# Routing and three feed-forward trees: two stages become one, chunk by chunk

## The diff under test

The functions of the two stages become one. Only chunk 0 is routed ahead; then the tiles run chunk by chunk with q, k and v in a row (24 tiles a chunk), and the steps of the next chunk's routing stand at fixed tiles of each engine's list. The weights of all three trees are split into high and low parts before, in tiles of their own. Routing tiles are single where they were double, the hidden tiles have three PSUM banks for five, and several buffers lie in memory that is free by then. SyncE's list begins with the first tree's weights and the second biases, and the inverse is stored and loaded among the first loads of choices. Of the engines' lists the diff shows the new ones.

```diff
+PROJECT_AT, ADD_AT, REFINE_AT, TURN_AT, NODES_AT, COMPARE_AT, SELECT_AT = 1, 2, 4, 7, 10, 11, 15
...
-def add_projected(nc, m, g, hand, gather, ins):
-
-
-    norm = Norm(m, g["x"], 2)
-    AHEAD = 4
+def route_trees(nc, m, g, hand, gather, ins):
+
+
+    norm = Norm(m, g["x"])
     NN = TREES * NODES
...
+    NH, NT_, NM, NP = 4, 3, 3, 3
+    HALF_HID = HID // 2
+    LAG = 3
+    PER = FF * HID
+    TILES = NCH * PER
+    att = m.sb("att", [P, 2, CH])
+    xnT = m.sb("xnT", [P, CH])
...
+    x_hi, x_lo = m.sb("x_hi", [P, 2, CH], F32R), m.sb("x_lo", [P, 2, CH], F32R)
+    wp = [[[m.sb(f"w{f}{k + 1}{part}", [P, LEAVES * LW], F32R) for part in ("hi", "lo")] for k in range(2)] for f in range(FF)]
+    hid_hi = [m.sb(f"hid_hi{i}", [P, CH], F32R) for i in range(NH)]
+    hid_lo = [m.sb(f"hid_lo{i}", [P, CH], F32R) for i in range(NH)]
+    chosen = [m.sb(f"chosen{i}", [P, HALF_HID, CH], BF16) for i in range(NM)]
+
+    raw = [g["w_raw"][:, i, :].bitcast(F32) for i in range(2)]
+    hid = [raw[0][:, 0:CH], raw[0][:, CH:2 * CH], raw[1][:, 0:CH]]
...
+    psH = [m.ps(f"psH{i}", [P, CH]) for i in range(NP)]
+    psO = [m.ps(f"psO{i}", [P, CH]) for i in range(2)]
+    psV = m.ps("psV", [P, CH])
+    bankA, bankB = m.ps("bankA", [P, CH]), m.ps("bankB", [P, CH])
+    psY = bankA[:, :].rearrange("p (t d) -> p t d", t=TPC)
+    psN = bankA[:, 0:TPC * NN].rearrange("p (t n) -> p t n", t=TPC)
+    psL = bankB[:, 0:CH // 2].bitcast(BF16)
...
+            def load_chosen(d):
+                if d >= NM:
+
+                    sp.wait_ge(hid_ready, (d - NM + 1) * HALF_HID)
+                k, f, i = d // (2 * FF), d // 2 % FF, d % 2 * HALF_HID
+                if d % (2 * FF) == 0:
+                    store_sel(k)
+                    sp.wait_ge(sel_stored[k], 16)
+                for side in range(2):
+                    src = bass.AP(g["sel_dram"].tensor, (f * LEAVES + 2 * i + side) * (B * T) + k * CH, [[0, LW], [2 * B * T, HALF_HID], [1, CH]])
+                    sp.dma_start(chosen[d % NM][side * LW:(side + 1) * LW, :, :], src).then_inc(chosen_loaded[d % NM], 16)
 
             hand.wait_heads(sp, B - 1)
-            gather.load_den(sp, B - 1)
-            gather.load_num(sp, B - 1)
             load_weights(0)
-            gather.store_inverse(sp, B - 1)
             sp.wait_ge(b2_cleared, 1)
             for i, name in enumerate("qkv"):
                 for r in (i * LEAVES, SELROW + i * LEAVES):
                     sp.dma_start(b2f[r:r + LEAVES, i, :], ins[f"L0_ffn_{name}_b2"]).then_inc(b2_loaded, 16)
-            gather.load_inverse(sp, B - 1)
-            load_weights(1)
-            load_weights(2)
+            gather.load_den(sp, B - 1)
+            gather.load_num(sp, B - 1)
             with nc.allow_non_contiguous_dma(reason="columns of biases, once"):
                 for f, nm in enumerate("qkv"):
                     sp.dma_start(g["b1"][:, f, :], ins[f"L0_ffn_{nm}_b1"].rearrange("(m l) h -> (l h) m", l=2)).then_inc(columns_loaded, 16)
                 for i, name in enumerate(["L1_ffn_mu_r", "L1_ffn_mu_k"]):
                     sp.dma_start(g["mu"][:, i:i + 1], ins[name].rearrange("(d o) -> d o", o=1)).then_inc(columns_loaded, 16)
-            for c in range(NCH):
-                store_sel(c)
+            load_weights(1)
+            load_chosen(0)
+            load_chosen(1)
+            gather.store_inverse(sp, B - 1)
+            load_chosen(2)
+            gather.load_inverse(sp, B - 1)
+            load_weights(2)
+            for d in range(3, 2 * FF * NCH):
+                load_chosen(d)
...
+            pool.memset(b2f, 0.0).then_inc(b2_cleared, 1)
+            divide(0)
+            split_weights(0, 0)
+            low_part(0)
+            split_weights(0, 1)
+            split_second_bias()
+            divide(1)
+            for f in range(1, FF):
+                for k in range(2):
+                    split_weights(f, k)
+            for c in range(1, NCH):
+                low_part(c)
+                if c + 1 < NCH:
+                    divide(c + 1)
...
+            compare(0)
+            descend(0)
+            dve.wait_ge(columns_loaded, 16 * (FF + 2))
+            for n in range(TILES + 1):
+                c, at = n // PER + 1, n % PER
+                if c < NCH:
+                    if at == ADD_AT:
                         add(c)
+                    if at == REFINE_AT:
+                        norm.refine(dve, c)
+                    if at == COMPARE_AT:
+                        compare(c)
+                    if at == COMPARE_AT + 1:
+                        descend(c)
+                if n < TILES:
+                    choose(n)
+                if n >= 1:
+                    low(n - 1)
...
+            norm.apply(act, 0)
+            turned(0)
+            selected(0)
+            for n in range(TILES):
+                c, at = n // PER + 1, n % PER
+                if c < NCH:
+                    if at == ADD_AT + 1:
+                        norm.take_root(act, c)
+                    if at == REFINE_AT + 1:
+                        norm.apply(act, c)
+                    if at == TURN_AT + 1:
+                        turned(c)
+                    if at == SELECT_AT + 1:
+                        selected(c)
+                act.wait_ge(hid_ready, n + 1)
+                if n >= NH:
+
+                    act.wait_ge(used, n - NH + 1)
+                act.activation(hid_hi[n % NH][:, :], hid[n % NT_], ACT.Relu).then_inc(hi_ready, 1)
+                o, i = n // HID - 1, n % HID
+                if o >= 0 and i == LAG + 1:
+                    take(o)
+                if o >= 0 and o % FF == FF - 1 and i == LAG + 3:
+                    keep(o // FF)
...
+            project(0)
+            turn(0)
+            nodes(0)
+            select(0)
             for n in range(TILES + LAG):
                 if n < TILES:
                     hidden(n)
                 if n >= LAG:
                     output(n - LAG)
+                o, i = n // HID - 1, n % HID
+                if o >= 0 and o % FF == FF - 1 and i == LAG + 2 and n < TILES:
+                    turn_values(o // FF)
+                c, at = n // PER + 1, n % PER
+                if c < NCH:
+                    if at == PROJECT_AT:
+                        project(c)
+                    if at == TURN_AT:
+                        turn(c)
+                    if at == NODES_AT:
+                        nodes(c)
+                    if at == SELECT_AT:
+                        select(c)
+            turn_values(NCH - 1)
...
-            with ExitStack() as two:
-                m2 = Mem(nc, two, "two")
-                g["x_hi"], g["x_lo"] = m2.sb("x_hi", [P, B * T], F32R), m2.sb("x_lo", [P, B * T], F32R)
-                g["wp"] = [[m2.sb(f"w{k + 1}{part}", [P, LEAVES * LW], F32R) for part in ("hi", "lo")] for k in range(2)]
-                phase("route", add_projected, hand, gather, ins)
-                phase("trees", trees)
+            phase("trees", route_trees, hand, gather, ins)
```

More of the change, by code:

```diff
@@ L1227, in add_projected @@
     limit = m.sb("limit", [P, NN])
-    bits = m.sb("bits", [P, 2, TPC, NN, 2], BF16)
+    bits = m.sb("bits", [P, TPC, NN, 2], BF16)
     way = [m.sb(f"way{d}", [P, TPC * TREES, 2 ** (d + 1)], BF16) for d in range(1, DEPTH - 1)]
[L1230 to L1234, removed]
@@ new lines, in route_trees @@
+    chosen = [m.sb(f"chosen{i}", [P, HALF_HID, CH], BF16) for i in range(NM)]
+    raw = [g["w_raw"][:, i, :].bitcast(F32) for i in range(2)]
+    hid = [raw[0][:, 0:CH], raw[0][:, CH:2 * CH], raw[1][:, 0:CH]]
+    early = g["v_tok"][:, :, :].rearrange("p t d -> p (t d)")
+    b2f, b2d = (early[:, i * FF * D:(i + 1) * FF * D].rearrange("p (f d) -> p f d", f=FF) for i in range(2))
+    b2s = early[:, 2 * FF * D:4 * FF * D].bitcast(BF16)[:, 0:PARTS * FF * D].rearrange("p (a f d) -> p a f d", a=PARTS, f=FF)
@@ L1242, in add_projected, with where @@
     w_loaded, sel_stored, columns_loaded = g["w_loaded"], g["sel_stored"], g["columns_loaded"]
-    w_hi, b2_cleared, b2_loaded = m.sem("w_hi"), m.sem("b2_cleared"), m.sem("b2_loaded")
+    w_hi, w_lo, b2_cleared, b2_loaded = m.sem("w_hi"), m.sem("w_lo"), m.sem("b2_cleared"), m.sem("b2_loaded")
     b2_high, b2_low, b2p_done = m.sem("b2_high"), m.sem("b2_low"), m.sem("b2p_done")
-    def first_weights(k):
-        return g["w1"][:, 0, :] if k == 0 else g["w2"][:, 0, :, :].rearrange("p m o -> p (m o)")
+    hidden_done, hid_ready, hi_ready, lo_ready = m.sem("hidden_done"), m.sem("hid_ready"), m.sem("hi_ready"), m.sem("lo_ready")
+    used, out_taken = m.sem("used"), m.sem("out_taken")
+    chosen_loaded = [m.sem(f"chosen_loaded{i}") for i in range(NM)]
+    v_turned, v_taken = m.sem("v_turned"), m.sem("v_taken")
+    def where(n):
+        return n // PER, n // HID % FF, n % HID
     with nc.Block() as block:
@@ L1284, in divide, with split_weights @@
             def divide(c):
[L1285 to L1288 removed]
+                if c >= 2:
+                    pool.wait_ge(projected, c - 1)
```

(158 more changed lines are left out.)

122 lines of the change are left out of this document (16 added, 106 removed).

## The computation

```python
def _fff(x, node_w, node_b, w1, b1, w2, b2):   # one tree; three of them: q, k, v
    ...
    for _ in range(DEPTH):                      # DEPTH = 4
        pw = node_w[cur]
        score = jnp.einsum('nd,nd->n', xf, pw) + node_b[cur]
        cur = 2 * cur + 1 + (score >= 0).astype(jnp.int32)
    leaf = cur - N_NODES
    sel = jax.nn.one_hot(leaf, N_LEAVES, dtype=xf.dtype)          # 16 leaves
    hidden_all = jax.nn.relu(jnp.einsum('nd,ldh->lnh', xf, w1) + b1[:, None, :])
    hidden = hidden_all * sel.T[:, :, None]
    out = jnp.einsum('lnh,lho->no', hidden, w2) + sel @ b2
    ...
q, k, v = (_fff(x, ...) for each tree)
attn = jax.nn.softmax(jnp.einsum('bqd,bkd->bqk', q, k) * scale, axis=-1)
...
x = x + _L0_attn_ref(_layernorm(x), ...)
x = x + _L0_ffn_ref(_layernorm(x), ...)          # the trees and the attention over them
x = x + _L1_attn_ref(_layernorm(x), ...)
x = x + _L1_ffn_ref(_layernorm(x), ...)
```

## Where the time went without the edit

| what | us |
|---|---|
| median of 3 runs (lowest, highest) | 1755.63 (1755.18, 1757.66) |
| the profiled execution: its time, its span | 1758.26, 1756.3 |
| first addition of "route" starts on VectorE | 490.05 |
| first and last gated tile of "trees" start on VectorE (192 tiles) | 554.3, 830.7 |
| TensorE and VectorE busy from 600 to 640 | 40.00, 38.01 |
| granted clock of TensorE, 530 to 540 and 600 to 640 | 0.50, 1.00 |
| one tile's gating and low part, VectorE: period without a wait | 1.26 |
| one chunk's addition and statistics, VectorE (516.20 to 518.26) | 2.1 |
| one chunk's comparisons and descent, VectorE (520.39 to 522.17) | 1.8 |
| one refinement of the inverse deviation, VectorE (495.04 to 495.99) | 0.95 |
| eight normalised rows on ScalarE (496.11 to 499.30) | 3.19 |
| SyncE's queue: the third tree's weights (506.57 to 510.68) | 4.1 |
| SyncE's queue: inverse stored (1.19), wait for it (0.6), loaded (0.52) | 2.3 |
| DMA issues: leaf choice stored, and gated rows landing | 1.6, 7.3 |

### Its profile

One profiled execution on the slowest core, in us unless ns is written; L12 is line 12 of the kernel. 1 busy time (PEld: TensorE's weight loads), 2 busy tenths in 40 slices (PEclk: granted clock), 3 DMA queues, 4 the chain that ended last, 5 costly groups with the idle time before them and its releaser, 6 DMA issues. The chain is left out here.

```text
span 1756.3 us, 47346 instructions
## 1 busy us (share of the span) xinstructions
PE 1582.5 (90%) x18858; PEld 1007.6 (57%) x18858; DVE 1473.9 (84%) x2120; ACT 1260.3 (72%) x2523; POOL 810.2 (46%) x1480
## 2 busy tenths in 40 slices
PE   5699899899966999999899569999999999999965
PEld 3366666666665878877688324444444444444444
DVE  7688889898676999988676779999999999999834
ACT  6488778787843445444565748898888988889855
POOL 6488888888944010000340334444444444444445
PEclk9699999999966999999999869999999999999978
DMA  7522232323264756666000351111211121112031
GB/s 249 212 87 87 90 93 88 96 90 97 62 139 64 95 90 92 94 89 63 1 1 0 148 194 51 60 53 57 70 53 59 52 72 55 54 60 63 24 77 48
DMA packets 119828, 141.86 MB, mean 81 GB/s; under 512 B 22205, under 2 KB 80698, under 8 KB 119610
## 3 DMA queue, kind: packets, MB, share of 16 engines
q1 hardware_dynamic: 119178, 138.78, 31.6%
q10 hardware_dynamic: 432, 0.07, 0.0%
HBM read 92.70 MB, written 44.98 MB: 78 GB/s over the span
## 5 line engine op out<-in xcount | busy, mean ns | idle before, releaser
L952 DVE TENSOR_REDUCE heads_mx<-heads_psM 128x1 f32<-128x1024 f32 x512 | 602.5, 1220 | 39.7 <-PE heads_psM L1044 23.5
L1023 ACT ACTIVATE heads_probs<-heads_psS 128x512 f32<-128x512 f32 x1024 | 546.4, 601 | 75.0 <-PE heads_psS L1067 69.0
L647 DVE TENSOR_REDUCE heads_mx<-heads_psM 128x1 f32<-128x1024 f32 (+7 forms) x512 | 356.6, 752 | 57.2 <-PE heads_psM L778 43.4
L731 ACT ACTIVATE heads_probs<-heads_psS 128x512 f32<-128x512 f32 x576 | 310.2, 604 | 82.9 <-PE heads_psS L743 77.8
L690 POOL TENSOR_TENSOR heads_probs<-heads_probs,one_ebias 128x512 f32<-128x512 f32 (+2 forms) x320 | 314.4, 999 | 60.9 <-ACT heads_probs L731 54.3
L992 POOL TENSOR_TENSOR heads_masked<-heads_probs,g_tri 128x128 f32<-128x128 f32 x512 | 226.1, 456 | 232.1 <-ACT heads_probs L1023 232.1
L1044 PE MATMUL heads_psM<-three_kS,three_qS 48*128 48x512 bf16 x1024 | 229.6, 393 | 10.5 <-DVE heads_mx L952 6.7
L1067 PE MATMUL heads_psS<-three_qS,three_kS 50*128 50x512 bf16 x1024 | 237.1, 389 | 0.3 <-ACT heads_probs L1023 0.3
L1597 ACT ACTIVATE trees_hid_hi<-trees_hid 128x512 fp32r<-128x512 f32 x192 | 121.7, 634 | 152.0 <-DVE trees_hid L1618 151.2
L804 PE MATMUL heads_psS<-one_qS,one_kS 50*128 50x512 bf16 (+3 forms) x768 | 151.2, 338 | 28.0 <-DMA one_qS<-heads_mrow 26.3
L1618 DVE SCALAR_TENSOR_TENSOR trees_hid<-trees_psH,g_b,trees_chosen 128x512 f32<-128x512 f32 x192 | 143.9, 750 | 31.1 <-DMA trees_chosen<-leaf_choice 13.3
(11 more groups left out here) (273 smaller groups left out, 3153.4 us busy)
## 6 DMA issues: line engine op xcount, KB each, us to landing
trees_chosen<-leaf_choice SPq DMA_DIRECT2D x96, 256.0 KB, 7.3
head_outputs<-g_small SPq DMA_DIRECT2D x128, 128.0 KB
one_qS<-q_parts SPq DMA_DIRECT2D x128, 96.0 KB
one_kS<-k_parts SPq DMA_DIRECT2D x128, 96.0 KB
three_qS<-q_parts SPq DMA_DIRECT2D x128, 96.0 KB
three_kS<-k_parts SPq DMA_DIRECT2D x128, 96.0 KB
q_parts<-g_w SPq DMA_DIRECT2D x8, 768.0 KB, 4.1
k_parts<-g_w SPq DMA_DIRECT2D x8, 768.0 KB, 6.0
```

Of the source, the lines that this page charges most:

```text
L647: last = dve.tensor_reduce(mx[:, p, qb:qb + 1], psM[(n * NM + i) % 2][:, at:at + w], AXX, ALU.max, negate=True)
L731: act.activation(probs[n % 2][:, slot * CH:(slot + 1) * CH], ring.bank(i)[:, :], ACT.Exp).then_inc(slot_taken, 1)
L952: dve.tensor_reduce(mx[:, n % 2, k:k + 1], psM[k % 2][:, :], AXX, ALU.max, negate=True).then_inc(max_taken, 1)
L1023: act.activation(probs[n % 2][:, kb, h * CH:(h + 1) * CH], ring.bank(i)[:, :], ACT.Exp).then_inc(slot_taken, 1)
```

## Timing with the edit

New time over old: 1.0077, so slower.

| | before | after |
|---|---|---|
| median, us (runs) | 1757.04 (6) | 1771.19 (6) |
| the profiled execution's span, us | 1756.3 | 1770.1 |
| first gated tile starts, us | 554.27 | 518.70 |
| last gated tile starts, us | 830.73 | 843.68 |
| the loop between them, us | 276.5 | 325.0 |

The ratio after to before is 1.0077, with a 95% interval of 1.0061 to 1.0092: slower by some 13.5 us. The trees start 35.6 us earlier and take 48.5 us longer; the difference, 12.9 us, is nearly all of the 13.8 us between the two spans.

What follows compares the result with a forecast made beforehand. TensorE was taken to set the pace of the trees, at 37.2 us a chunk before stalls. From 1755.6 us, 35 saved ahead of the loop and 28 added in it gave 1748.6, say 1748 us, range 1732 to 1768.

Steps and rivals of the forecast that it cites:

- The first gated tile comes 35 us earlier: Ahead of the trees: the first tile waits only for chunk 0's routing and SyncE's queue, starting near 519, 35 us earlier.
- TensorE spends an estimated 2.5 us a chunk on routing: In the loop: routing takes TensorE 5.05 us a chunk at half clock, an estimated 2.5 us at full clock.
- VectorE's 35.1 us a chunk: In the loop: about 4.9 us routing beside 24 tiles at 1.26 us; TensorE still sets the chunk at 37.2 us.
- In-order blocks: In the loop: VectorE's addition and statistics (2.1 us) and ScalarE's normalised rows (1.6 us) stall tiles 1.1 us a chunk.
- Two microseconds for weights still arriving: In the loop: 2 us for weights still arriving, on top of 303 us for the eight chunks.
- The named way to a slower end: In the loop: blocks stop engines in turn or a choice lands late; 41.5 us a chunk, kernel 1770 us; slower 0.28.

## Looking back

### Why the prediction was wrong

It forecast 1748 us, faster; the change measures 1771.19 us, slower by a factor of 1.0077 (1.0061 to 1.0092). The main cause is one wait in TensorE's list that the forecast did not have. Once a chunk TensorE turns the last chunk's value rows, the third tree's outputs (`turn_values`), at tile 5, and there it stands for ScalarE's copy of them: 12.6 us over six chunks, up to 2.1 us each, and after three of these waits its granted clock fell, which cost an estimated 5.2 us more. With only that turn moved to tile 13 (and ScalarE's copy of its result from tile 6 to 14) the kernel took 1756.54 us, the same as the kernel before (0.9993, 0.9976 to 1.0011).

Point by point:

- *The first gated tile comes 35 us earlier, near 519, by chunk 0's routing and the order of SyncE's list.* The number came out, in part by luck: 554.27 became 518.70, but two terms were off and cancelled: SyncE's list ended at 505.3 and not at 509.5, and from the store of the choice to the gated tile it took 13.4 us (505.31 to 518.70) and not 8.9. The six variants of the kernel started their first tile between 513.2 and 521.9.
- *TensorE spends an estimated 2.5 us a chunk on routing in the loop.* A little low: the rows of the loop give 3.1 us (18.4 us over six chunks). The forecast halved the 5.05 us that the route stage before spends on a chunk, as if that stage ran at half clock throughout; its granted clock was 0.50 from 520 to 540 but 0.64 from 510 to 520 and 0.61 on average from 486 to 545, and 0.61 of 5.05 us is 3.1.
- *VectorE's 35.1 us a chunk fit under TensorE's 37.2.* This held. With the turn of the value rows moved, a chunk takes 38.53 us, of which TensorE is busy 37.6 and VectorE 36.1.
- *In-order blocks stall the tiles for 1.1 us a chunk, so a chunk takes 38.3 us.* This is the step that failed. Chunks 1 to 6 took 40.84 us; six of them at 2.5 us over the forecast make 15 us of the 20 us by which the loop exceeded the sum of its terms. The term of 1.1 us measured about 3.2: 2.3 us a chunk of TensorE's time are idle and an estimated 0.9 go to the lower clock; with the 34.6 us of the tiles as before and 3.1 of routing they add up to 40.9. With the turn moved, 0.9 us a chunk stay idle (5.37 over six), near the estimate. The estimate took the blocks as short stalls of the tiles and left out the place in TensorE's own list where it waits for the slower engines: the turn needs ScalarE's copy, the copy stands behind the high part of tile 4, and that stands behind VectorE's addition, statistics and refinement for the next chunk, 3.0 us put ahead of that tile. In the kernel before, the turn stands at the same place with none of these blocks ahead of it, and TensorE's waits for this copy were 0.7 us in all. With VectorE's blocks moved behind tile 4 (the other routing steps moved along) and the turn left where it is, the wait shrank to 1.1 us a chunk, the clock no longer fell, and the kernel took 1759.31 us: most of the lost time came back, 11.9 us of the 14.7 that moving the turn gave. What makes the rest of the wait was not tested; the trace shows VectorE waiting 0.85 to 1.91 us for the rows of tile 4 ahead of it, so late rows may have taken the blocks' place there.
- *Two microseconds for weights still arriving.* Mis-sized: chunk 0 took 46.2 us, 5.9 us over its forecast of 40.3. SyncE stood 7.1 us for the stored reciprocals, then issued their load and the third weights ahead of the rows for tile 12, and VectorE waited 4.96 us there. TensorE's granted clock over this chunk was 0.89, which the forecast left out as well.

```profile
544.42 0.75 DVE L1431 SCALAR_TENSOR_TENSOR g_w<-trees_psH,g_b,trees_chosen 128x512 f32<-128x512 f32 x1 [4.96 <-DMA trees_chosen<-leaf_choice]
```

  With the rows' load put ahead, the wait came back four tiles later: TensorE waited 4.3 us for the third tree's low weights and VectorE 5.29 us at the same tile, and the kernel took 1768.89 us. Which of memory traffic and order sets this 46 us was not settled.
- *The named way to a slower end: blocks that stop the engines in turn, or a choice that lands late, 1770 us.* The first half of it is what happened, at nearly that time. The late choice was there too (VectorE waited 7.9 us for rows over seven chunks), but with the turn moved VectorE waited no less, 10.6 us, and the chunk was 2.3 us shorter; so it is not the main cause. What it costs by itself is open. With the selection two tiles earlier the waits stayed at 7.9 us (1767.71 us), because SyncE stored the choice only behind its wait for a free buffer; with the store put ahead of that wait too they were 9.0 us (1769.06 us), because the store then landed later.

The balance was right in kind: a head 35 us shorter against a longer loop. With the turn moved, the choice earlier and the rows' load ahead, the kernel took 1750.29 us (0.9964, 0.9947 to 0.9981), near the forecast, with chunks of 38.55 us for its 38.3 and a first chunk of 45.4 us for its 40.3.

### What to carry to other kernels

When work of the next step is laid between the tiles of a running loop, the new blocks delay not only their own results but every older step that stands behind them; look for the places where the pacing engine waits in its list for the others, and move those further back than the blocks' length (here eight tiles back were enough for blocks of 3.0 us on VectorE). The Trainium skill ("PSUM — Partial Sum Buffer", Engine vs sequencer instructions) says that the queues of ScalarE, VectorE and GpSimd are strictly first in, first out, and that matmuls start and complete in program order; the trace agrees: the copy at 656.49 follows the high part at 655.96, and no matmul starts between 654.64 and the turn at 657.13. A saving ahead of the loop (35.6 us here) and a cost in it (6.2 us a chunk here, 2.3 of them the avoidable wait with its falls of the clock) have to be weighed by the number of chunks.

### What the runs showed of the hardware

- The same wait of 2.1 us was followed by a lower granted clock in some chunks only: 0.63 for 616 to 620 us, with one output matmul 0.43 us after the other for 0.23, but 1.00 after the wait at 655. In the traces of five kernels with the turn at tile 5 (the kernel after, and the ones with the choice earlier, the store ahead, the rows' load ahead or VectorE's blocks later), TensorE waited 27 times for 2.0 to 2.3 us at this turn, and a fall followed 13 of these waits; with only the turn moved there was no such wait in chunks 1 to 7, and the clock stayed at 1.00.
- A load of gated rows (256 KB) from DRAM took 5.5 to 16.9 us from issue to landing in the kernel after, median 8.3. The 48 KB store of a choice landed in a median of 1.7 us there, but when it was sent ahead of SyncE's wait for a free buffer, with rows under way, SyncE stood 4.0 us for each.
